# Expert weights turned by ScalarE behind a DRAM scratch, with later output products and a reordered set-up

**Profile.** How to read it: one execution, slowest core, us unless ns; L and a number is a source line. 1 busy time by engine, 2 the same in 40 slices (tenths; PEclk the granted TensorE clock), 3 DMA queues, 4 the chain that set the end, 5 groups by cost and what they waited for, 6 DMA issues and landing times.

```text
span 3032.7 us, 46880 instructions
## 1 busy us (share of the span) xinstructions
PE 2970.0 (98%) x15402; PEld 2431.6 (80%) x15402; DVE 2420.2 (80%) x5764; ACT 2532.4 (84%) x3854; POOL 1955.8 (64%) x2455
## 2 busy tenths in 40 slices
PE   6899999999999999999999999999999999999996
PEld 5678888888887888888888888888878888888875
DVE  3878888888887888888888788888878888888884
ACT  3888888888888888888888888888888888888884
POOL 2666666666666666666666666666666666666763
PEclk8999999999999999999999999999999999999998
DMA  3455555555555555555555555555555555555555
GB/s 96 96 130 128 122 126 129 125 125 127 129 124 129 127 126 124 127 126 124 131 129 124 122 131 123 129 126 128 124 129 127 125 124 128 125 124 130 129 124 120
DMA packets 188360, 378.33 MB, mean 125 GB/s; under 512 B 18899, under 2 KB 122324, under 8 KB 188116
## 3 DMA queue, kind: packets, MB, share of 16 engines
q0 software_dynamic: 53248, 201.34, 36.9%
q1 hardware_dynamic: 134868, 173.99, 18.3%
HBM read 90.05 MB, written 83.89 MB: 57 GB/s over the span
## 4 chain that ended last, share of the span: by engine, by line
PE 95%; DMA 2%; issue 1%; DVE 1%; POOL 1%; ACT 1%; SPq 0%; POOLq 0%; DVEq 0%
PE banks L529 86%; PE banks L547 3%; PE banks L534 2%; PE banks L608 2%; PE banks L601 1%; DMA wexp<-wexp 1%; DMA sums<-in_L_ffn_keys_dram 0%; SPq L353 0%; POOL sums L418 0%; DMA gT<-w_way 0%; DVE w_blocks L783 0%; PE banks L513 0%; POOL rstd L404 0%; PE banks L520 0%; PE banks L498 0%
## 5 line engine op out<-in xcount | busy, mean ns | idle before, releaser
L418 POOL TENSOR_TENSOR sums<-scores 128x1024 f32<-128x1024 f32 x512 | 1033.9, 2019 | 749.7 <-ACT scores L653 749.7
L404 POOL TENSOR_TENSOR rstd<-var_eps,minus_half 128x1 f32<-128x1 f32 x512 | 498.0, 1110 | 69.0 <-DVE var_eps L855 35.7
L529 PE MATMUL banks<-ue,gT 128*128 128x256 f32 x2048 | 528.9, 412 | 13.7 <-DMA gT<-w_way 13.7
L529 PEld LDWEIGHTS banks<-ue,gT 128*128 128x128 f32 x2048 | 502.7, 336 | 16.1 <-DMA gT<-w_way 14.5
L529 PE MATMUL banks<-xn2T,wupT 128*128 128x128 f32 x4096 | 498.8, 275 | 3.1 <-DVE state L821 3.1
L529 PEld LDWEIGHTS banks<-xn2T,wupT 128*128 128x128 f32 x4096 | 487.4, 192 | 10.1 <-DVE state L821 3.6
L529 PE MATMUL banks<-deT,xn2T 128*128 128x512 f32 x1024 | 481.3, 592 | 0.0
L529 PE MATMUL banks<-wdownT,hT 128*128 128x256 f32 x2048 | 465.0, 380 | 6.0 <-ACT y_sb L650 6.0
L529 PEld LDWEIGHTS banks<-wdownT,hT 128*128 128x128 f32 x2048 | 380.5, 191 | 54.2 <-issue 7.5
L529 PEld LDWEIGHTS banks<-deT,xn2T 128*128 128x128 f32 x1024 | 185.1, 190 | 130.8 <-issue 123.4
L783 DVE STREAM_TRANSPOSE w_blocks<-wexp 128x1024 f32<-128x1024 f32 x128 | 260.9, 2039 | 4.8 <-DMA wexp<-wexp 4.6
(11 more groups left out here) (135 smaller groups left out, 6695.9 us busy)
## 6 DMA issues: line engine op xcount, KB each, us to landing
wexp<-wexp POOLq DMA_DIRECT2D x128, 1024.0 KB, 8.0
wexp<-wexp POOLq DMA_DIRECT2D x128, 512.0 KB, 4.6
w_way<-w_blocks SPq DMA_DIRECT2D x128, 512.0 KB, 2.6
gT<-w_way SPq DMA_DIRECT2D x512, 128.0 KB, 3.0
x_in<-_attn_hidden_states_dram SPq DMA_DIRECT2D x128, 128.0 KB, 2.9
out_dram<-x_out SPq DMA_DIRECT2D x128, 128.0 KB, 1.7
wexp<-in_L_ffn_W_up_dram SPq DMA_DIRECT2D x1, 1024.0 KB, 8.3
prob<-in_L_ffn_down_embed_dram SPq DMA_DIRECT2D x1, 1024.0 KB, 10.9
```

The source lines that it names most:

```text
L404: return nc.gpsimd.tensor_tensor(rstd[:, n, m:m + 1], var_eps[:, n, m:m + 1], minus_half[:, :], ALU.pow)
L418: return nc.gpsimd.tensor_tensor(sums[:, k, :, :], scores[:, k, 0:XIN].unsqueeze(2).broadcast_to([P, XIN, NKEYS]), scores[:, HEADS + k, :] ...
L529: last = nc.tensor.matmul(out, lhs(c), rhs(c), start=(start and c == 0), stop=(stop and c == chunks - 1))
```

**Timings so far.**

| | before |
|---|---|
| time, median (lowest to highest) | 3030.0 us (3028.74 to 3034.31) |
| profiled execution: time / span | 3034.47 us / 3032.7 us |
| granted TensorE clock, mean | 0.992 |
| PE, PEld busy | 2970.0 us (98%), 2431.6 us (80%) |
| ACT, DVE, POOL busy | 2532.4 us (84%), 2420.2 us (80%), 1955.8 us (64%) |
| chain that ended last | PE 95% of the span |

**Computes.**

```python
x = x + layernorm(linear_attention(layernorm(x), w_q, w_k, w_v, memory, memory_norm, gate) @ w_o.T)
xn = layernorm(x)
q = xn @ W_q.T                                   # 2 sides x 4 heads x 64
sim = einsum(q, keys)                            # 64 keys on each side
sx, ix = top_k(sim[0], 8); sy, iy = top_k(sim[1], 8)
scores, pk = top_k(sx[..., :, None] + sy[..., None, :], 8)   # over the 64 pairs
indices = take(ix * 64 + iy, pk)                 # 8 of 1024 experts a head
w = silu(einsum(xn, down_embed[indices]) * softmax(scores))
experts = einsum(w, up_embed[indices])
dense = silu(xn @ W_up.T) @ W_down.T             # 1024 hidden features
x = x + layernorm(dense + experts)
```

**Change tried.**

- The turned blocks are written to the scratch in another order, and gathered into a new buffer `g_parts`, of which there is one. ScalarE copies this in each step into `gT`, which now holds each chunk's 128 columns side by side (`[P, 2, EC, P]` in place of `[P, 2, P, EC]`).
- The products into `y_ps`, and all that follows them, are one step later: 11 stages, and a third buffer of `hT`.
- In the set-up the first tile of x, the keys and the query weights are loaded ahead of `up_embed`, `down_embed` and `W_down`; the turning of the last two, and the centring of `ue` and `wdownT`, move into the first steps of the pipeline.

```diff
-        hT = sb("hT", [P, 2, IC, P])
-        gT = sb("gT", [P, 2, P, EC])
+        hT = sb("hT", [P, 3, IC, P])
+        gT = sb("gT", [P, 2, EC, P])
+        g_parts = sb("g_parts", [P, BLOCKS, EC, BLOCK])
...
-        STAGES = 10
+        STAGES = 11
...
+            for dst, src in ((wo_in, w_o), (mem_in, memory), (wq_in, w_q), (wk_in, w_k), (wv_in, w_v)):
+                sp.dma_start(dst[:, :, :], src.rearrange("(c p) n -> p c n", p=P)).then_inc(s_w_att, 16)
+            sp.dma_start(x_in[:, 0, :], x_tiles[:, chunk_of(0), seq_of(0), :]).then_inc(s_x_loaded, 16)
+            sp.dma_start(wup_in[:, :, :], W_up.rearrange("(c p) n -> p c n", p=P)).then_inc(s_w_up, 16)
+            sp.dma_start(keys_in[:, :, :, :], keys.rearrange("h k s n -> k h s n")).then_inc(s_w_route, 16)
+            sp.dma_start(wrq_in[:, :, :], W_rq.rearrange("(g n) d -> n g d", n=KDIM)).then_inc(s_w_route, 16)
+            for dst, src, s_in in ((ue, up_embed, s_w_ue), (de_in, down_embed, s_w_de), (wdown_in, W_down, s_w)):
+                sp.dma_start(dst[:, :, :], src.rearrange("(c p) n -> p c n", p=P)).then_inc(s_in, 16)
...
                 if t[7] is not None:
                     sp.wait_ge(s_expert_weights_blocks_turned, t[7] + 1)
                     sp.dma_start(w_way[t[7] % 2, :, :], w_blocks[:, :]).then_inc(s_expert_weights_blocks_out[t[7] % 2], 16)
+                    wait(sp, s_expert_weights_T_ready, t[7])
                     moved(sp, s_expert_weights_blocks_out, t[7], 1)
-                    gather(gT[:, t[7] % 2, :, :], w_way[t[7] % 2, :, :], s_expert_weights_blocks_in[t[7] % 2])
+                    gather(g_parts[:, :, :, :].rearrange("p i c t -> p i (c t)"), w_way[t[7] % 2, :, :], s_expert_weights_blocks_in[t[7] % 2])
...
-                if t[7] is not None:
-                    moved(pe, s_expert_weights_blocks_in, t[7], BLOCKS)
-                    product(y_ps, EC, lambda c: gT[:, t[7] % 2, :, c], lambda c: ue[:, c, :], start=False).then_inc(s_y_in_psum, 1)
+                if t[8] is not None:
+                    pe.wait_ge(s_expert_weights_T_ready, t[8] + 1)
+                    product(y_ps, EC, lambda c: gT[:, t[8] % 2, c, :], lambda c: ue[:, c, :], start=False).then_inc(s_y_in_psum, 1)
...
                     nc.scalar.activation(cdif[:, :, :], cdif[:, :, :], ACT.Exp).then_inc(s_cand_exp_ready, 1)
+                if t[8] is not None:
+                    moved(act, s_expert_weights_blocks_in, t[8], BLOCKS)
+                    nc.scalar.copy(gT[:, t[8] % 2, :, :].rearrange("p c (i t) -> p i c t", t=BLOCK), g_parts[:, :, :, :]).then_inc(s_expert_weights_T_ready, 1)
+                if t[5] is not None:
                     act.wait_ge(s_head_0_sums_ready, t[5] + 1)
...
-                    nc.vector.transpose(turned_blocks(w_blocks, EC), blocks(wexp[:, HEADS - 1, :])).then_inc(s_expert_weights_blocks_turned, 1)
+                    nc.vector.transpose(w_blocks[:, :], blocks(wexp[:, HEADS - 1, :])).then_inc(s_expert_weights_blocks_turned, 1)
```

More of the change, by code:

```diff
@@ L171, in sandwich_kernel @@
         u_ps = (bank[2], bank[1])
-        s_w_att, s_w_up, s_w_de, s_w_ue, s_w = (sem(n) for n in (
-            "attention_weights_in", "up_weights_in", "down_embed_in", "up_embed_in", "other_weights_in"))
+        s_w_att, s_w_up, s_w_de, s_w_ue, s_w, s_w_route = (sem(n) for n in (
+            "attention_weights_in", "up_weights_in", "down_embed_in", "up_embed_in", "down_weights_in", "route_weights_in"))
         s_const = sem("constants_ready")
@@ L273, in sandwich_kernel @@
         s_expert_weights_blocks_in = [sem(f"expert_weights_blocks_in_{n}") for n in range(2)]
+        s_expert_weights_T_ready = sem("expert_weights_T_ready")
         s_state_zero = sem("state_zeroed")
@@ L331, in sandwich_kernel @@
                            wdownT[:, 2 * pair:2 * pair + 2, :].rearrange("p c n -> p (c n)")))
[L332 to L336, removed]
+        FIRST = DC * 2 + len(parts)
+        LATE = turned[FIRST:]
+        SET_GATE, SET_TURNED = 0, 1
+        SET_WVO = SET_TURNED + FIRST
+        SET_MEM, SET_KEYS, SET_ROUTE = SET_WVO + 1, SET_WVO + 2, SET_WVO + 3
+        SET_LATE = SET_ROUTE + DC
+        SET_ALL = SET_LATE + len(LATE)
         GATE_SUM, GATE_ALL = 1, 6
         CENT_WO, CENT_ALL = 2, 6
-        ATT_LOADS, LOADS = 5, 3
+        ATT_LOADS, ROUTE_LOADS = 5, 2
         block = ctx.enter_context(nc.Block())
@@ L362, in gather @@
                 for j in range(BLOCKS):
-                    sp.dma_start(dst[j * BLOCK:(j + 1) * BLOCK, :, :].rearrange("p (i t) c -> p i (t c)", t=BLOCK),
+                    sp.dma_start(dst[j * BLOCK:(j + 1) * BLOCK, :, :],
                                  way.rearrange("(i q) (j n) -> j q i n", q=BLOCK, j=BLOCKS)[j]).then_inc(s_in, 16)
@@ L368, in body @@
                     wait(sp, s_x_loaded, 16 * t[0])
[L369 to L372, removed]
+                    if t[0] > 0:
+                        sp.dma_start(x_in[:, t[0] % SLOTS, :], x_tiles[:, chunk_of(t[0]), seq_of(t[0]), :]).then_inc(s_x_loaded, 16)
+                if t[10] is not None:
+                    sp.wait_ge(s_x_out_ready, t[10] + 1)
+                    sp.dma_start(out_tiles[:, chunk_of(t[10]), seq_of(t[10]), :], x_out[:, :]).then_inc(s_x_stored, 16)
                 if t[7] is not None:
@@ L458, in body @@
                     power(LN_M, t[4] % 2).then_inc(s_x_mid_rstd, 1)
-                if t[8] is not None:
-                    pool.wait_ge(s_y_var_eps, t[8] + 1)
-                    power(LN_Y, t[8] % 2).then_inc(s_y_rstd, 1)
+                if t[9] is not None:
+                    pool.wait_ge(s_y_var_eps, t[9] + 1)
+                    power(LN_Y, t[9] % 2).then_inc(s_y_rstd, 1)
                 if t[4] is not None:
@@ L488, in _ @@
                              start=True, stop=True).then_inc(s_set_ps, 1)
-            come = {0: (s_w_att, ATT_LOADS), 4: (s_w_up, 1), 4 + len(parts): (s_w_de, 1), 4 + 2 * len(parts): (s_w, LOADS)}
-            for n, (blocks, _) in enumerate(turned):
+            come = {0: (s_w_att, ATT_LOADS), 4: (s_w_up, 1)}
+            for n, (blocks, _) in enumerate(turned[:FIRST]):
                 if n in come:
@@ L499, in _ @@
                 last.then_inc(s_set_ps, 1)
[L500 to L506, removed]
             pe.wait_ge(s_set_sb, SET_TURNED + 2)
@@ L515, in _ @@
                 last.then_inc(s_set_ps, 1)
+            pe.wait_ge(s_w_route, 16 * ROUTE_LOADS)
+            b = setup_bank(SET_KEYS)
+            for side in range(SIDES):
+                for h in range(HEADS):
+                    g = side * HEADS + h
+                    last = nc.tensor.transpose(b[0:KDIM, g * NKEYS:(g + 1) * NKEYS], keys_in[:, h, side, :],
+                                               ident[0:NKEYS, 0:NKEYS])
+            last.then_inc(s_set_ps, 1)
             pe.wait_ge(s_set_sb, SET_KEYS + 1)
@@ L522, in _, with late @@
                 last.then_inc(s_set_ps, 1)
+            pe.wait_ge(s_set_sb, SET_LATE)
+            def late(part):
+                for n in part:
+                    pe.wait_ge(s_w_de if n < len(parts) else s_w, 16)
+                    wait(pe, s_set_sb, SET_LATE + n - 3)
+                    for k, w in enumerate(LATE[n][0]):
+                        last = nc.tensor.transpose(bank[4 + n % 4][:, k * P:(k + 1) * P], w, ident[:, :])
+                    last.then_inc(s_set_ps, 1)
             pe.wait_ge(s_mem_x, 16 * DC)
-            pe.wait_ge(s_set_sb, SET_ALL)
-            pe.wait_ge(s_cent, CENT_ALL)
             def product(out, chunks, lhs, rhs, start=True, stop=True):
@@ L551, in body @@
                     turn(t_ps, xn1).then_inc(s_xn1T_in_psum, 1)
-                if t[7] is not None:
-                    pe.wait_ge(s_hidden_1_ready, t[7] + 1)
-                    pe.wait_ge(s_hidden_0_ready, t[7] + 1)
+                if t[8] is not None:
+                    if t[8] == 0:
+                        pe.wait_ge(s_cent, CENT_ALL)
+                    pe.wait_ge(s_hidden_1_ready, t[8] + 1)
+                    pe.wait_ge(s_hidden_0_ready, t[8] + 1)
                     if not steady:
-                        wait(pe, s_y_ready, t[7])
-                    product(y_ps, IC, lambda c: hT[:, t[7] % 2, c, :], lambda c: wdownT[:, c, :], stop=False).then_inc(s_y_hidden_in_psum, 1)
+                        wait(pe, s_y_ready, t[8])
+                    product(y_ps, IC, lambda c: hT[:, t[8] % 3, c, :], lambda c: wdownT[:, c, :], stop=False).then_inc(s_y_hidden_in_psum, 1)
                 if t[5] is not None:
@@ L581, in body @@
                     last.then_inc(s_up_0_in_psum, 1)
-                if t[7] is not None:
-                    moved(pe, s_expert_weights_blocks_in, t[7], BLOCKS)
-                    product(y_ps, EC, lambda c: gT[:, t[7] % 2, :, c], lambda c: ue[:, c, :], start=False).then_inc(s_y_in_psum, 1)
+                if t[8] is not None:
+                    pe.wait_ge(s_expert_weights_T_ready, t[8] + 1)
```

(47 more changed lines are left out.)

**Outcome.** Run time went down by 2.2%.

The time fell from 3029.37 us to 2962.68 us (medians of four runs each; 2961.71 to 2964.64 after). The ratio is 0.9777, with a 95% interval of 0.976 to 0.9794. The two profiled executions differ by a little more, 3032.7 against 2960.0 us of span, as the one of before lay near the top of its runs.

The account below looks back on a forecast made before the run. The prediction took TensorE to bound the kernel in the middle. From 3030 us it took 64 for the expert product and 8 for the set-up, and added 2 for the additional stage: 2960 us, range 2940 to 2990 us.

Parts of the forecast that it names:

- TensorE bounds the middle, so what its product loses, the step loses: Middle steps: TensorE is busy 98% of the span and every other engine waits for it once or more a step.
- 64 us from the product, in all 128 steps: Expert product: with contiguous chunks it costs what the dense one does, 63.9 us less, all on the path, 0.50 us a step.
- The copy of 1.06 us just fits into a wait of 1.25 us, with 0.2 us left: ScalarE, each step: the added 1.06 us copy fits its 1.25 us idle before the hidden eviction, some 0.2 us left.
- The strongest way to the other side: ScalarE's strided copy takes 2.0 us, overruns by 0.8, each step 0.3 us longer: about 3060 us; chance of slower 0.04.
- 8 us from the set-up, as part of the lead comes back in the first steps: Set-up: keys loaded earlier and eight groups of turning left for later save 8 us, part coming back in the first steps.
- 2 us lost at the end to the additional stage: End of the kernel: the additional stage costs about 2 us, the copy and its handshakes.

**Why the prediction was right, and where it was off.**

The prediction said 2960 us, and 2962.68 us was measured. The main cause of the gain is the one that it named: TensorE no longer loads the expert weights from columns eight elements apart. A load of 128 x 128 went from 336 to 191 ns, the expert product of a step from 4.10 to 3.62 us, and with ScalarE equally loaded (2.07 us of copying a step in both kernels) the layout alone made the difference between 3083.88 and 3028.62 us. Put alone on the kernel before, it took the time from 3031.42 to 2975.9 us.

That the sum came within 3 us is in part luck. The layout alone brought 55.5 us and not 64, and the set-up alone 7.9 us; together these are 63.4 of the 66.7 us measured. The 2 us that the prediction charged for the later stage were not seen, and the remaining 3.3 us lie within the interval of the ratio, which is about 5 us to either side.

**TensorE bounds the middle, so what its product loses, the step loses.** Right for the middle. (That every other engine waits for TensorE in each step holds for ScalarE and VectorE; GpSimd waits in the trace for ScalarE, VectorE and DMAs.) The loads of the strided chunks kept TensorE busy for 502.7 of the 528.9 us of their product; contiguous, they take 380.5 of 463.3 us. The same matmul came every 0.26 us behind loads of 336 ns (4.10 us for 16) and every 0.23 us behind loads of 191 ns (3.62 us for 16). The Trainium skill, "TensorE: Matmul & The Clock Gate", section "Back-to-back issue gap", says that in a stream of loads and matmuls the spacing is set by both. With that rule the trace agrees. The granted clock was 1.00 in the middle, the level of 2.4 GHz, before and after, so it has no part in this.

**64 us from the product, in all 128 steps.** The right mechanism, some 8 us too much. The busy time of the product did fall by 65.6 us, but with the layout alone the kernel gained 55.5 us (51 to 60 us by the interval), and in the whole change the steps from tile 4 to tile 127 gave 54.7 us. A middle step gave 0.48 us. Steps at the end of the input, which have no state update, gave nothing: they took 21.92 us before and 21.93 us after. The timeline after shows why in one of them:

```profile
2821.73 1.03 ACT L716 COPY gT<-g_parts 128x1024 f32<-128x1024 f32 x1
...
2826.12 1.03 PE L547 MATMUL banks<-wvo,xn1T 128*128 128x256 f32 x4
...
2826.82 0.60 ACT L735 ACTIVATE hT<-banks 128x512 f32<-128x512 f32 x1
...
2827.47 1.16 PE L547 MATMUL banks<-xn1T,wqT 128*128 128x128 f32 x8 [0.32 <-ACT hT L735]
```

There TensorE has less to do, the hidden eviction comes without a wait, and TensorE waits for it. Its query product starts 1.35 us after the product ahead of it, where in such a step before it started 0.87 us after (2874.45 and 2875.32 us): 0.48 us, all that the layout gives. So here the copy which the change brought in has put ScalarE on the path and taken the gain back. Seven such steps at 0.5 us are some 3.5 us (an estimate).

**The copy of 1.06 us just fits into a wait of 1.25 us, with 0.2 us left.** Right in kind, and the remainder was too small: the copy took 1.03 us and left 0.49 us. It pushed ScalarE by 0.76 us only. The next instruction starts 0.94 us after the copy starts, since consecutive instructions overlap a little. Another 0.13 us had been spent before on waiting for VectorE's `mix`: the square of `mix` came 1.18 us after the exponential ahead of it, and 1.05 us after it now. With the copy made twice the step grew by 0.47 us and the kernel took 3028.62 us, so the room is real and small.

**The strongest way to the other side: a copy of 2.0 us eats the gain and ends near 3060 us.** The mechanism is true, its price was too high. With 2.07 us of copying and contiguous chunks a step took 23.00 us, as before (23.01 us) and not 0.3 us more, and the kernel 3028.62 us. The copy of the change was not strided: ScalarE writes runs of 32 elements, in 1.03 us. With the old order in `gT` its write did take 2.07 us, TensorE's loads were slow as well, and the kernel took 3083.88 us. In the change none of the three engines on this way steps over eight elements any more. VectorE's turn of the blocks also fell, from 2.04 to 1.24 us. The Trainium skill, "SBUF — State Buffer", section "Door 1: The DMA port swizzle", says that consecutive accesses within a line of 16 bytes run at full bandwidth and that each step to a new line costs; eight fp32 elements are 32 bytes. With that the trace agrees in direction for three engines: TensorE's load 336 against 191 ns, VectorE's write 2.04 against 1.24 us, ScalarE's write 2.07 against 1.03 us. No run here has a step of two to four elements.

**8 us from the set-up, as part of the lead comes back in the first steps.** The size is right, within a wide interval: with the set-up part alone on the kernel before, the ratio was 0.9974 (0.9961 to 0.9988), 7.9 us (3.6 to 11.8 us). The reason was another. The lead was 11.95 us at the first tile and 12.48 us at the second, by which time the turning and centring moved into the first steps were over. The 3.1 us lost then fell into two steps in which the granted clock was 0.85 and 0.92, against 0.92 and 1.00 before, with as many matmuls. With the whole change the clock was 1.00 in both, and they took 20.44 and 20.68 us in place of 23.42 and 21.95 us. With the strided order put back, which leaves the work of these steps as it is, the first was at 0.85 again. What moves the clock from one run to the next stays open.

**2 us lost at the end to the additional stage.** Not seen: from the last tile's denominators to the end the trace shows 74.4 us, against 77.1 us before. With ten stages it was 75.4 us with the layout alone and 75.0 us with the set-up alone. The granted clock differs there too (0.76 before and 0.86 after in about the last 25 us), so differences of this size say little. At the start the later stage even gave 2.4 us: between tiles 3 and 4 no output product ran yet, and the step took 20.48 in place of 22.93 us. No run had the stage alone. The ratios of the layout alone and of the set-up alone multiply to 0.9790, which lies within the interval of the whole change, 0.976 to 0.9794. So what the later stage and the third buffer of `hT` are worth in total stays below what was measured here, and they weren't needed for the gain in the middle: with the copy in the same step and 10 stages, a middle step also took 22.53 us.

**What to carry to other kernels.**

When two products of one shape differ in the mean of their weight loads, look at the layout of the stationary operand first: the difference of their busy times, here 64 us, is a fair forecast of the gain where TensorE sets the pace, and rather its upper end: the layout alone gave 55.5 us here. To buy it with a copy on another engine, find the wait in that engine's timeline that the copy can fill, and check it in every kind of step; it was enough in the middle and not at the end of the input. An experiment that puts a stride back moves it to the writer as well, so pair it with a run that loads the writer equally. And before a difference of a few microseconds in the first steps is put down to work moved there, compare the granted clock of these steps.

**What the runs showed of the hardware.**

The later gather runs beside other transfers. It is issued behind ScalarE's copy, in a middle step 1.0 us after the larger of the two accumulating DMAs of `wexp`, where it had been issued 3.9 us ahead of it. From issue to landing it took 7.9 us where it had taken 3.0 us; the load of x rose from 2.9 to 6.7 us, and that accumulating DMA from 8.0 to 9.2 us. With the layout alone, copied in the same step, the three took 2.9, 2.9 and 8.0 us, so it is the later place and not the new order that costs them this. GpSimd now waits for that accumulation, 102.7 us in 128 steps. All of this stayed off the path in the middle, where TensorE has no wait.
